# Softmax pass of a graph attention layer: the value multiply moved to GpSimd, three constant matmuls added per super

### What is the reference?

```python
logits = (q[dst] * k[src]).sum(-1) * scale + (edge_attr @ ew + eb)
amax = jax.ops.segment_max(logits, dst, num_segments=n)
pe = jnp.exp(logits - amax[dst])
ssum = jax.ops.segment_sum(pe, dst, num_segments=n)
w = pe / jnp.clip(ssum[dst], 1e-06)
o = jax.ops.segment_sum(w[:, :, None] * v[src], dst, num_segments=n)
```

### What was edited?

The multiply of the value rows leaves VectorE's body for a body of GpSimd's with the same waits and the same signal. TensorE, after the scatter of a super, multiplies `warm`, a constant tile of ones (128 x 512, bf16), by the identity into bank 5, `FILL` = 3 times; nothing reads that bank.

```diff
@@ -1447,7 +1447,7 @@
 
                 dst, v = deep("dst", [P, SUPER]), deep("v", [P, TILES, D])
                 apart, picks = b("apart", [P, SUPER]), Picks("sm", b("pick", [P, 2, SUPER], BF16))
-                zeros = b("zeros", [2, TILES * 3 * HEADS], BF16)
+                zeros, warm = b("zeros", [2, TILES * 3 * HEADS], BF16), b("warm", [P, SUPER], BF16)
                 below, highest, vals = b2("below", [P, TILES * HEADS]), b2("highest", [P, TILES * HEADS]), deep("vals", [P, TILES, ACC_W])
                 hot = b2("hot", [P, TILES, P])
 
@@ -1457,6 +1457,7 @@
                 scatter = Scatter("sm", S, hot, ACC_W, 5)
                 MAX = (0, 1)
 
+                FILL = 3
                 MAXIMUM, BELOW, LOAD_V, EXPONENT, WEIGHT, SCATTER = 1, 2, 2, 3, 4, 5
                 with nc.Block() as block:
                     @block.sync
@@ -1477,6 +1478,17 @@
                     def _(pool):
                         number_nodes(pool, None, node_row, S["nodes"])
 
+                        def body(stage):
+                            if stage(WEIGHT):
+                                s, r, k = stage(WEIGHT)
+                                pool.wait_ge(S["weight"], s + 1)
+                                pool.wait_ge(S["v_in"][r], 16 * (k + 1))
+                                pool.tensor_tensor(vals[r][:, :, 0:D].rearrange("p j (h c) -> p j h c", c=HD),
+                                                   v[r][:, :, :].rearrange("p j (h c) -> p j h c", c=HD),
+                                                   vals[r][:, :, D:ACC_W].unsqueeze(3).to_broadcast([P, TILES, HEADS, HD]),
+                                                   ALU.mult).then_inc(S["vals"], 1)
+                        slots(pool, WEIGHT, body)
+
                     @block.tensor
                     def _(pe):
                         picked, scattered = picks.counters(pe), scatter.counters(pe)
@@ -1492,6 +1504,8 @@
                             if stage(SCATTER):
                                 s, r, k = stage(SCATTER)
                                 scatter.products(pe, scattered, far, r, vals[r], (S["vals"], s + 1))
+                                for _ in range(FILL):
+                                    pe.matmul(bank(5), ident_b[:, :], warm[:, :], start=True, stop=True)
                             if stage(MAXIMUM):
                                 s, r, k = stage(MAXIMUM)
 
@@ -1532,6 +1546,7 @@
                         number_nodes(None, dve, node_row, S["nodes"])
                         dve.memset(vals[0][:, :, :], 0.0)
                         dve.memset(hot[0][:, :, :], 0.0)
+                        dve.memset(warm[:, :], 1.0)
                         dve.memset(zeros[:, :], 0.0).then_inc(S["set"], 1)
                         dve.memset(acc[:, :, :], 0.0).then_inc(S["sums_free"], 1)
                         dve.wait_ge(S["sums_free"], 1)
@@ -1552,14 +1567,6 @@
                                 dve.wait_ge(S["maxima_used"], s + 1)
                                 dve.tensor_tensor(under, logits[:, bass.ds(s, 1), :].rearrange("p a (j h) -> p (a j) h", h=HEADS),
                                                   highest[r % 2][:, :].rearrange("p (j h) -> p j h", h=HEADS), ALU.subtract).then_inc(S["below"], 1)
-                            if stage(WEIGHT):
-                                s, r, k = stage(WEIGHT)
-                                dve.wait_ge(S["weight"], s + 1)
-                                dve.wait_ge(S["v_in"][r], 16 * (k + 1))
-                                dve.tensor_tensor(vals[r][:, :, 0:D].rearrange("p j (h c) -> p j h c", c=HD),
-                                                  v[r][:, :, :].rearrange("p j (h c) -> p j h c", c=HD),
-                                                  vals[r][:, :, D:ACC_W].unsqueeze(3).to_broadcast([P, TILES, HEADS, HD]),
-                                                  ALU.mult).then_inc(S["vals"], 1)
                         slots(dve, SCATTER, body)
                         q = value(dve, scattered[0], 1)
                         dve.wait_ge(S["sums"], q)
```

### What does the profiler show before the change?

The page is one execution under the profiler, slowest core; times in us unless marked ns, Lnnn a source line. Parts: engine busy times, 40 slices in busy tenths (PEclk is TensorE's granted clock), DMA queues, the critical chain, the costliest instruction groups (busy, mean ns, idle before and its releaser), DMA issues. The chain is left out here.

```text
span 8543.4 us, 249109 instructions
## 1 busy us (share of the span) xinstructions
PE 6370.7 (75%) x43500; PEld 4258.2 (50%) x43501; DVE 5559.4 (65%) x14407; ACT 4605.3 (54%) x7842; POOL 4629.7 (54%) x4730
## 2 busy tenths in 40 slices
PE   1788888888648888888884677777666658888884
PEld 1455555555435555555553434343333337776664
DVE  5667676777656666677776566666666666665556
ACT  3445555555334555555552567777777765555542
POOL 0777777777427777777772477777666520000000
PEclk9999999999869999999996655555555555555555
DMA  4445445555225445445451577777666545444442
GB/s 151 134 135 134 135 134 133 134 135 134 73 62 135 134 133 135 135 134 133 134 134 45 162 214 217 215 215 204 194 184 178 167 121 167 156 148 143 135 133 74
DMA packets 1002205, 1233.71 MB, mean 144 GB/s; under 512 B 305427, under 2 KB 647422, under 8 KB 1000674
## 3 DMA queue, kind: packets, MB, share of 16 engines
q1 hardware_dynamic: 776358, 718.99, 28.5%
q0 software_dynamic: 225792, 514.10, 22.5%
HBM read 1091.01 MB, written 141.49 MB: 144 GB/s over the span
## 5 line engine op out<-in xcount | busy, mean ns | idle before, releaser
L823 POOL DMA_INDIRECT conv_rows<-src_table,conv_idx x3136 | 3105.4, 990 | 955.2 <-issue 919.4
L1243 POOL DMA_INDIRECT lg_rows<-kv_table,lg_idx x1568 | 1482.8, 946 | 792.8 <-issue 594.2
L663 PE MATMUL ps<-dst_parts,lg_pick 128*128 x5268 | 668.3, 304 | 671.9 <-ACT lg_pick L648 668.0
L743 PEld LDWEIGHTS ps<-conv_vals,conv_hot 128*128 128x128 f32 x7024 | 916.0, 191 | 504.9 <-issue 349.7
L743 PE MATMUL ps<-sm_vals,sm_hot 128*128 128x136 f32 x3512 | 952.2, 452 | 202.9 <-DVE acc L729 137.7
L887 ACT ACTIVATE conv_sq<-ps 128x512 f32<-128x512 f32 x784 | 468.1, 597 | 1108.2 <-PE ps L853 1010.0
L663 PEld LDWEIGHTS ps<-dst_parts,lg_pick 128*128 x5268 | 522.1, 132 | 1052.3 <-issue 1021.1
L847 PE MATMUL ps<-conv_rows,ident_b 128*128 128x512 bf16 x2352 | 646.8, 384 | 523.6 <-DMA conv_rows<-src_table,conv_idx 478.3
L926 DVE TENSOR_REDUCE conv_var<-conv_sq 128x32 f32<-128x512 f32 x784 | 536.5, 684 | 760.3 <-ACT conv_sq L887 734.6
L743 PE MATMUL ps<-conv_vals,conv_hot 128*128 128x129 f32 x7024 | 938.6, 276 | 108.8 <-DVE acc L729 104.2
L1391 DVE CUSTOM_DVE_ANT_0 acc<-ps,acc 128x512 f32<-128x512 f32 x976 | 635.4, 689 | 549.9 <-ACT acc L1306 497.5
(11 more groups left out here) (223 smaller groups left out, 9447.7 us busy)
## 6 DMA issues: line engine op xcount, KB each, us to landing
conv_dst<-dst_rows SPq DMA_DIRECT2D x784, 256.0 KB
acc<-dst_rows SPq DMA_DIRECT2D x392, 256.0 KB
v_edges<-lg_rows SPq DMA_DIRECT2D x392, 256.0 KB
sm_dst<-dst_rows SPq DMA_DIRECT2D x392, 256.0 KB, 3.3
sm_v<-v_edges SPq DMA_DIRECT2D x392, 256.0 KB, 2.6
conv_rows<-src_table,conv_idx POOLq DMA_INDIRECT x3136
conv_ea<-ea_parts SPq DMA_DIRECT2D x784, 36.0 KB
lg_rows<-kv_table,lg_idx POOLq DMA_INDIRECT x1568
```

The source lines that it names most:

```text
L663: last = pe.matmul(to[:, j, :], names, part, start=False, stop=False, skip_group_check=True)
L743: last = pe.matmul(bank(SUMS[g])[:, 0:self.width], self.hot[g][:, j, :], vals[:, j, 0:self.width], start=(j == 0), stop=(j == TILES - 1))
L823: pool.indirect_dma_start(rows[r][:, j, :], None, src_table, bass.IndirectOffsetOnAxis(idx[r][:, j:j + 1], 0)).then_inc(S["rows_in"][r], 16)
L1243: pool.indirect_dma_start(rows[r][:, j, :], None, kv_table, bass.IndirectOffsetOnAxis(idx[r][:, j:j + 1], 0)).then_inc(S["rows_in"][r], 16)
```

### How fast was the old version?

| what | value |
|---|---|
| profiled execution, its own time | 8545.18 us |
| its span | 8543.4 us |
| TensorE matmul busy | 6370.7 us (75%) |
| VectorE busy | 5559.4 us (65%) |
| ScalarE busy | 4605.3 us (54%) |
| GpSimd busy | 4629.7 us (54%) |

### What was predicted before the run?

TensorE was taken to bound the softmax pass at 3.58 us a super; 2.74 us of work plus 0.15 of waits made 2.9, gaining 0.68 x 386 = 262 us, 8547 to about 8285. Predicted 8280 us, range 8170 to 8480.

### Did it help?

Run time stayed within half a per cent, down by 0.17%.

The changed kernel took 8534.05 us (median of 20 runs, 8526.23 to 8546.74), the kernel before 8551.34 us beside it (20 runs): a ratio of 0.9983, with a 95% interval of 0.9976 to 0.9990. That is faster by 17 us, where 267 were forecast.

A forecast was written before the change was run, and what follows sets the result against it.

The forecast's parts named there:

- The clock rises and holds with three fills: Softmax pass: three constant matmuls per super remove most of TensorE's idle time, so the clock rises early from 1.2 to 2.4 GHz.
- TensorE's work would fall to 2.74 us a super: Softmax pass at 2.4 GHz: 3.03 us, less 1.12 x 0.99 for faster scatter records, plus 0.82 for three fills.
- TensorE bounds it: Softmax pass, 3.58 us per super: TensorE, busy 422.82 of 500 us at 1.2 GHz, was taken to set the time.
- 0.15 us of waits: Softmax pass after the change: TensorE's waits left per super, added to 2.74 us of work to give 2.9 us.
- It alone would bring little: Moving the multiply takes 0.69 us per super from VectorE and stays hidden on GpSimd, but gains little without the fill.
- The way to the other side: Softmax pass: clock stays at 1.2 GHz, fills cost 1.64 us, a super 4.67, total about 8965 us; chance of slower 0.20.

### Why was the prediction wrong?

**The main cause.** The time of the pass is not set by the array's matmuls but, for the supers with one pair, by TensorE's sequencer: the register, branch and semaphore instructions between the matmuls, which the profile does not count as busy. One of them was priced. (Each ratio is to the kernel before on the same chip.) Doing the one register load per super, with the splitting of its word, twice lengthened the kernel before by 251 us (ratio 1.0293), and the kernel with the fill alone, at a granted clock of 0.87 instead of 0.50, by 257 us; adding two 512-column matmuls per super to the latter changed nothing (0.9958 against 0.9954). With three quarters of the multiply taken off both engines the time stayed as well (0.9959). A turn of four supers with one pair each took 12.10 us before, 12.14 after the change and 12.11 with five fills. Halving the time of the scatter's matmuls therefore brought almost nothing. That load accounts for some 0.65 us of the 2.9 us of such a super; that the rest is TensorE's sequencer too is argued, not shown. VectorE's and ScalarE's sequencers load the same word for each super, and no run did their loads twice, so that they sit on the same round is open.

**The clock rises and holds with three fills: right, but not for the reason given.** The granted clock went from 0.50 to 0.94 in the pass, with the fill alone too. With the move and one fill it averaged 0.61. The reason was that the fills take away most of TensorE's idle time, up to the 80 to 90% busy of the convolution passes. They did not: the busy share of the stretch fell from 85% to 76%, and the clock held all the same. That part was luck. TensorE: Matmul & The Clock Gate of the Trainium skill (The HAM clock gate) describes a clock that is throttled by default and released by activity, at 1.2 or 2.4 GHz; the runs agree, as the move alone left it at 0.50 and added matmuls brought it up.

**TensorE's work would fall to 2.74 us a super: right.** The stretch 7020 to 8400 us shows 1042.46 us busy over 389 supers, 2.68 us, and some 2.73 with the fills' missing records.

**"TensorE bounds it": this step failed.** It was read from 85% busy at the lower clock, and the sum then left 0.15 us of waits to a super, a term without a row behind it and less than the kernel before had. Measured were (1380 - 1042.46) / 389 = 0.87 us (0.81 with the missing records), against (1380 - 1177.92) / 386 = 0.52 before. The freed array time turned into idle time, because it had run beside the sequencer. 0.72 us a super more than forecast, over 386 supers, is 278 us (0.66 and 255 us with the missing records), the size of the whole gain forecast.

**What the clock did give** lies at the 47 supers with a second pair, whose matmuls wait for the first pair's matmuls, then for new marks and for the sum of the same bank. At one such place it was 3.31 us from scatter to scatter before and 2.32 after. Over the pass these 47 supers took 300 us before, 266 after and 258 with the fill alone, while the 344 others took 1094, 1117 and 1101. The fill without the move measured 39 us (0.9954).

**"It alone would bring little", of the move: the sign was missed.** It loses 33 us alone (1.0038) and some 25 us beside the fill, which is the difference of 0.9983 and 0.9954. The multiply itself stayed nearly hidden on GpSimd: the scatter waited for it 24.2 us in the stretch, where it had waited 15.3 for VectorE's. But beside it VectorE's marks took 1084 ns on average instead of 692. With GpSimd's multiply cut to a quarter, its operation at 402 ns, the marks were back at a median of 693 ns and the time at 0.9959. That contention is the cost of the move is what this speaks for; the run shortens the multiply too and does not part the two. Of the two parts measured each by itself, 39 us gained less 33 lost would leave 6; measured are 17 (9 to 21), within the intervals of the parts.

**The way to the other side** was a clock that stays down and fills that cost 1.64 us a super. With one fill and the move the clock did mostly stay down, and the time was 1.0038, that of the move alone. The forecast was 1.05 for three fills, so some 1.016 for one: fills behind the scatter ran in time that the array had free. Three fills at the lower clock were not seen in any run.

What is left open, besides the other engines' sequencers: which of the other steps of TensorE's (branches, semaphore waits, a round through VectorE) make up the rest of the 2.9 us, and why the three fills cost 46 us more when they stand ahead of the scatter instead of behind it.

### What carries over to other kernels?

A busy share of 85% on an engine does not show that its array bounds the loop. Compare start-to-start times of an operation that comes once a round: if they stay when the operations between them get faster, something else sets the pace. In loops with run-time bounds, a register loaded per round is worth pricing by doing it twice; a cost that shows in full when doubled lies on the path, and here taking it out is the change to try before any faster matmul (no run took it out). And before an elementwise operation moves to GpSimd, look at what VectorE will be doing beside it.

### What did the runs show that was not expected?

- One register load with its splitting on TensorE's sequencer costs 0.64 to 0.66 us per super, at a granted clock of 0.50 and of 0.87. DMA: Bandwidth & Descriptors of the Trainium skill (Latency and other measured facts) gives about 600 ns as the floor of a `tensor_load`; the runs agree, with 0.64 us and more for the load and the splitting together.
- With the multiply of 0.69 us gone, VectorE did not come to the marks much sooner: after the change it stood idle 0.79 us ("issue") between the subtraction and the marks, where the multiply and 0.28 us had stood before. It seems that its own sequencer needs this time anyway.
- Either engine pays, whichever starts second. In 31 cases the marks started first and kept their 690 ns, and GpSimd's multiply took 1430 ns on average (1612 at most) instead of 1057. In some 300 the multiply started first and kept its 1060 ns, and the marks took 1263 ns on average (1536 at most).
- Three fills of 512 columns a super hold the clock at 0.94 in a stretch in which TensorE was busy 76% of the time, and in the kernel before it stayed at 0.50 in a stretch with 85%.
